# Gated layer of a transformer block: four output tiles by halves of the queries, four whole, with the last norm tile turned after two tiles

### What does this kernel compute?

```python
x = x + attention(layernorm(x))          # x: [8, 512, 256]
n = layernorm(x)
h = silu(n @ w1.T * w1_s) * (n @ w2.T * w2_s)   # gated layer, 256 -> 1024
h = gelu(h @ h1.T * h1_s)                # deep layer, 1024 -> 1024
h = gelu(h @ h2.T * h2_s)                # deep layer, 1024 -> 1024
x = x + h @ w3.T * w3_s                  # 1024 -> 256
```

### Which lines change?

The gated stage becomes 12 tiles. Tiles 0 to 3 are the first four feature tiles for the first half of the queries, tiles 4 to 7 the same features for the second half, and tiles 8 to 11 the last four features for all 512 queries, with gate and up in a bank each and an increment of `gated_done` after each bank. The whole tiles use matmuls, silu, product, cast and subtraction of 512 columns. The last norm tile's normalisation (`ln2_apply`) stands at the head of VectorE's gated stage instead of ahead of tile 2, its transposes ahead of tile 2 instead of tile 5, and its split after tile 2 instead of tile 4. The waits of the neighbouring stages are recounted.

```diff
-GATED = 2 * NH
+GATED = NH + NH // 2
+GATED_BANKS = 2 * NH
+
+def gated_tile_of(s):
+    if s < NH:
+        half = s // (NH // 2)
+        return half, s % (NH // 2), slice(half * HALF, (half + 1) * HALF)
+    return None, s - NH // 2, slice(0, SEQ)
...
             def gated_tile(r, s, general):
-                half, m = s // NH, s % NH
+                half, m, cols = gated_tile_of(s)
...
-                else:
+                elif s < NH:
                     pe.wait_ge(mul_done, GATED * r + s - 3)
-                if m == 0:
+                if s in (0, NH // 2):
                     pe.wait_ge(x2lo_done, NT * r + NT // 2 * (half + 1))
...
                 for u in range(2):
+                    if half is None:
+                        out = bank[DOWN_BANKS[2 * (s % 2) + u]][:, :]
+                        if s < NH + 2:
+                            pe.wait_ge(mul_done, GATED * r + s - NH + s - 3 + u)
+                        elif u == 0:
+                            pe.wait_ge(silu_done, GATED * r + s - 1)
+                        else:
+                            pe.wait_ge(mul_done, GATED * r + s - 1)
+                    else:
+                        out = bank[DOWN_BANKS[s % 4]][:, u * HALF:(u + 1) * HALF]
...
-                mm.then_inc(gated_done, 1)
+                    if half is None or u == 1:
+                        mm.then_inc(gated_done, 1)
...
             def deep_quarter(r, n, quarter, general):
-                        pe.wait_ge(mul_done, GATED * (r + 1) - 1 + n)
+                        pe.wait_ge((silu_done, mul_done)[n], GATED * (r + 1))
...
-                        pe.wait_ge(up_split, GATED * r + NH + kk + 1)
+                        pe.wait_ge(up_split, GATED * r + NH // 2 + kk + 1)
...
                     for s in range(GATED):
-                        if s == 5:
+                        if s == 2:
                             ln2_transposes(r - 1, NT - 1)
                         gated_tile(r, s, general)
...
             # ScalarE
                 for s in range(GATED):
...
+                    if half is None:
+                        act.wait_ge(gated_done, GATED_BANKS * r + NH + 2 * (s - NH) + 1)
+                        act.wait_ge(mul_done, GATED * r + (2 * s - NH - 2 if s < NH + 2 else s - 1))
+                        src, dst = bank[DOWN_BANKS[2 * (s % 2)]][:, :], silu[:, 2 * (s % 2):2 * (s % 2) + 2, :]\
+                            .rearrange("p s c -> p (s c)")
...
+                    nc.scalar.activation(dst, src, ACT.Silu, scale=scales[:, 0, m:m + 1]).then_inc(silu_done, 1)
                     if s:
                         up_hi(s - 1)
-                    if s == 4:
+                    if s == 2:
                         keep_x2hi(r, NT - 1)
...
             # VectorE
             def gated(r):
+                ln2_apply(r, NT - 1)
                 for s in range(GATED):
...
+                    nc.vector.scalar_tensor_tensor(a_act[:, m, cols], up, scales[:, 1, m:m + 1], gate,
+                                                   ALU.mult, ALU.mult).then_inc(mul_done, 1)
                     if s == 2:
-                        ln2_apply(r, NT - 1)
...
-                    if s == 4:
                         keep_x2lo(r, NT - 1)
```

More of the change, by code:

```diff
@@ L512, in _ @@
                     load_x1(r + 1)
-                sp.wait_ge(gated_done, GATED * (r + 1))
+                sp.wait_ge(gated_done, GATED_BANKS * (r + 1))
                 for slot in UP_SLOTS:
@@ L622, in scores @@
                 else:
-                    pe.wait_ge(mul_done, GATED * a - 2)
+                    pe.wait_ge(mul_done, GATED * a - 1)
                 lo = 0 if i else P
@@ L741, in gated_tile @@
                         pe.wait_ge(v_kept, 2 * NT * 2)
-                else:
+                elif s < NH:
                     pe.wait_ge(mul_done, GATED * r + s - 3)
-                if m == 0:
+                if s in (0, NH // 2):
                     pe.wait_ge(x2lo_done, NT * r + NT // 2 * (half + 1))
                 slot = UP_SLOTS[m // 2]
-                if half == 0 and m % 2 == 0:
+                if half != 1 and m % 2 == 0:
                     if r:
@@ L751, in gated_tile @@
                         pe.wait_ge(w_placed, SLOTS)
-                cols = slice(half * HALF, (half + 1) * HALF)
                 for u in range(2):
+                    if half is None:
[8 more added lines that the diff above has]
+                        out = bank[DOWN_BANKS[s % 4]][:, u * HALF:(u + 1) * HALF]
                     for kk in range(NF):
@@ L760, in gated_tile @@
                                 rhs = rhs.bitcast(F32)
-                            mm = nc.tensor.matmul(bank[DOWN_BANKS[s % 4]][:, u * HALF:(u + 1) * HALF],
-                                                  lhsT.bitcast(F32) if general else lhsT, rhs,
+                            mm = nc.tensor.matmul(out, lhsT.bitcast(F32) if general else lhsT, rhs,
                                                   start=(kk == 0 and part == 0), stop=(kk == NF - 1 and part == 1))
-                mm.then_inc(gated_done, 1)
+                    if half is None or u == 1:
+                        mm.then_inc(gated_done, 1)
             def deep_quarter(r, n, quarter, general):
@@ L1027, in gated @@
                 for s in range(GATED):
[L1028 to L1032, removed]
+                    half, m, cols = gated_tile_of(s)
+                    if half is None:
[3 more added lines that the diff above has]
+                            .rearrange("p s c -> p (s c)")
+                    else:
+                        act.wait_ge(gated_done, GATED_BANKS * r + s + 1)
+                        if s >= 4:
+                            act.wait_ge(mul_done, GATED * r + s - 3)
+                        src, dst = bank[DOWN_BANKS[s % 4]][:, 0:HALF], silu[:, s % 4, :]
+                    nc.scalar.activation(dst, src, ACT.Silu, scale=scales[:, 0, m:m + 1]).then_inc(silu_done, 1)
                     if s:
                         up_hi(s - 1)
-                    if s == 4:
+                    if s == 2:
                         keep_x2hi(r, NT - 1)
@@ L1254, in gated @@
             def gated(r):
+                ln2_apply(r, NT - 1)
                 for s in range(GATED):
-                    half, m = s // NH, s % NH
-                    if s == 2:
-                        ln2_apply(r, NT - 1)
[L1259 to L1262, removed]
-                    if s == 4:
+                    half, m, cols = gated_tile_of(s)
+                    dve.wait_ge(silu_done, GATED * r + s + 1)
+                    if half is None:
+                        dve.wait_ge(gated_done, GATED_BANKS * r + NH + 2 * (s - NH) + 2)
+                        gate = silu[:, 2 * (s % 2):2 * (s % 2) + 2, :].rearrange("p s c -> p (s c)")
+                        up = bank[DOWN_BANKS[2 * (s % 2) + 1]][:, :]
+                    else:
+                        gate, up = silu[:, s % 4, :], bank[DOWN_BANKS[s % 4]][:, HALF:SEQ]
+                    nc.vector.scalar_tensor_tensor(a_act[:, m, cols], up, scales[:, 1, m:m + 1], gate,
+                                                   ALU.mult, ALU.mult).then_inc(mul_done, 1)
+                    if s == 2:
                         keep_x2lo(r, NT - 1)
```

### Where does the old version spend its time?

The page is one execution under the profiler, slowest core; times in us unless marked ns, Lnnn a source line. Parts: engine busy times, 40 slices in busy tenths (PEclk is TensorE's granted clock), DMA queues, the critical chain, the costliest instruction groups (busy, mean ns, idle before and its releaser), DMA issues.

```text
span 1082.3 us, 21614 instructions
## 1 busy us (share of the span) xinstructions
PE 1050.4 (97%) x7602; PEld 878.4 (81%) x7602; DVE 643.6 (59%) x1988; ACT 718.1 (66%) x1776; POOL 450.8 (42%) x622
## 2 busy tenths in 40 slices
PE   6869999999999999999999999999999999999998
PEld 3547878898788977889778897889878898889887
DVE  5865576556765568556675566655576555556322
ACT  3966676955958658667586576785676955966422
POOL 5642463433624418235263254542463431532433
PEclk9889999999999999999999999999999999999999
DMA  8788569455565356555483654736556365432540
GB/s 317 288 281 247 172 206 307 127 180 176 193 180 156 122 188 228 147 156 175 135 264 107 195 166 136 244 98 196 175 166 189 109 181 179 123 109 76 179 136 21
DMA packets 112797, 190.16 MB, mean 176 GB/s; under 512 B 7216, under 2 KB 66864, under 8 KB 111664
## 3 DMA queue, kind: packets, MB, share of 16 engines
q1 hardware_dynamic: 112256, 182.45, 54.2%
q10 hardware_dynamic: 432, 6.29, 1.4%
HBM read 150.97 MB, written 45.09 MB: 181 GB/s over the span
## 4 chain that ended last, share of the span: by engine, by line
PE 79%; ACT 9%; DVE 5%; POOL 3%; issue 2%; DMA 1%; SPq 0%; ACTq 0%; POOLq 0%; DVEq 0%
PE bank L791 35%; PE bank L761 11%; PE bank L818 5%; PE bank L562 5%; PE bank L693 5%; ACT Sm L974 4%; PE bank L629 4%; PE bank L659 3%; PE bank L667 3%; DVE Sm L1177 2%; PE bank L593 2%; ACT L994 2%; PE bank L720 1%; POOL b_lo L1469 1%; PE bank L704 1%
## 5 line engine op out<-in xcount | busy, mean ns | idle before, releaser
L974 ACT ACTIVATE Sm<-Sm,smin 128x260 f32<-128x260 f32 (+2 forms) x512 | 241.3, 473 | 154.2 <-DVE smin L1177 153.7
L791 PE MATMUL bank<-b_hi,W 128*128 128x512 f32 x512 | 209.3, 409 | 0.0
L791 PE MATMUL bank<-a_hi,W 128*128 128x512 f32 x512 | 206.5, 403 | 0.1
L791 PE MATMUL bank<-b_lo,W 128*128 128x512 f32 x512 | 201.1, 393 | 0.0
L791 PE MATMUL bank<-a_lo,W 128*128 128x512 f32 x512 | 200.8, 392 | 0.0
L761 PE MATMUL bank<-x_hi,W 128*128 128x256 f32 x512 | 125.0, 286 | 0.0
L761 PE MATMUL bank<-x_lo,W 128*128 128x256 f32 x512 | 123.4, 283 | 0.0
L1478 POOL TENSOR_TENSOR a_lo<-a_act,a_hi 128x256 fp32r<-128x256 f32 x128 | 94.4, 741 | 61.8 <-ACT a_hi L1025 61.7
L1177 DVE CUSTOM_DVE_ANT_0 Sm<-bank,msk,gmin 128x256 f32<-128x256 f32 x256 | 108.2, 478 | 9.3 <-PE bank L629 7.0
L791 PEld LDWEIGHTS bank<-a_hi,W 128*128 128x128 f32 x512 | 96.4, 188 | 17.5 <-DVE a_act L1260 0.3
L791 PEld LDWEIGHTS bank<-a_lo,W 128*128 128x128 f32 x512 | 96.5, 188 | 17.0
(11 more groups left out here) (136 smaller groups left out, 2197.7 us busy)
## 6 DMA issues: line engine op xcount, KB each, us to landing
W<-w_scratch SPq DMA_DIRECT2D x168, 512.0 KB, 4.1
qk_scratch<-split SPq DMA_DIRECT2D x56, 512.0 KB, 4.1
Qs<-qk_scratch SPq DMA_DIRECT2D x112, 128.0 KB, 4.4
Ks<-qk_scratch SPq DMA_DIRECT2D x14, 1024.0 KB, 8.9
w_scratch<-in_ffn_w SPq DMA_DIRECT2D x22, 512.0 KB, 7.0
x_in<-in_x SPq DMA_DIRECT2D x8, 512.0 KB, 7.3
stage_a<-in_ffn_w ACTq DMA_DIRECT2D x2, 2048.0 KB, 9.5
x<-in_x SPq DMA_DIRECT2D x8, 512.0 KB, 3.9
```

The source lines that it names most:

```text
L791: mm = nc.tensor.matmul(bank[n % 2][:, :], lhsT.bitcast(F32) if general else lhsT, rhs, start=(kk == 0 and part == 0), stop=(kk == NH - 1 ...
L974: ex = nc.scalar.activation(row, row, ACT.Exp, bias=smin[:, r, c:c + 1], scale=-1.0, accum_out=rowsum[:, i % 2, col:col + 1])
```

### How long did it take before?

| | before |
|---|---|
| median of 3 runs | 1086.2 us (1084.67 to 1086.23) |
| profiled execution, its own time | 1084.15 us |
| its span in the trace | 1082.3 us |
| TensorE matmul busy | 1050.4 us (97%) |
| TensorE weight load busy | 878.4 us (81%) |
| VectorE busy | 643.6 us (59%) |
| ScalarE busy | 718.1 us (66%) |
| GpSimd busy | 450.8 us (42%) |
| matmuls of the gated layer (L761) | 125.0 + 123.4 us in 2 x 512 |
| granted TensorE clock, mean | 0.992 |

### What happened to the run time?

Change in run time: +0.55%.

The changed kernel takes 1091.61 us, the median of 5 runs (1090.55 to 1093.55), against 1086.23 us before (5 runs, 1084.67 to 1088.25). The ratio is 1.0055, 95% interval 1.0038 to 1.0072: slower by about half a per cent.

The account below looks back on a forecast made before the run. TensorE was taken to bound the kernel where the change acts. Per stage, 0.93 us of waiting less 0.41 us saved gave 0.52 us, times eight stages 4.2 us slower: 1090.4 us, range 1087.4 to 1092.8.

Parts of the forecast that it names:

- TensorE bounds the stage, so its gains and losses go to the end: Gated stage: TensorE's matmuls follow without a gap, so whatever it saves or waits reaches the end almost whole.
- 64 matmuls of 256 columns become 32 of 512 and save 0.41 us a stage: Gated stage's whole tiles: 7.68 us of matmuls become 7.27 us, a saving of 0.41 us a stage.
- The longer evictions have room: Gated stage's banks: two tiles of 3.6 us lie between a bank's writing and its reuse.
- The split sits behind the silu of tile 2 and ends 2.75 us after that tile begins, while tile 4 comes after 1.92 us: Norm's last tile: ScalarE's high part, then VectorE's subtraction take 2.75 us; TensorE reaches tile 4 in 1.92 us.
- TensorE stands for 0.83 us and needs about 0.1 us to start again: 0.93 us: Ahead of tile 4: a wait of 0.83 us plus about 0.1 us restart, 0.93 us lost a stage.
- Turning the tile sooner does not help: Norm's last tile: sooner transposes gain nothing, since the high part sits behind the silu of tile 2.
- Eight equal stages at 0.52 us: All gated stages: 0.93 us lost less 0.41 saved is 0.52 us each, times eight 4.2 us.
- The last stage's extra wait and slack elsewhere set against each other: Last stage may wait for the normalised tile; waits elsewhere may take up some loss; set against each other, unsized.

### Why was the prediction right in its mechanism, and which terms it had wrong?

The kernel is slower because TensorE now stands ahead of tile 4 of each gated stage until the low part of the norm's last tile is made. That costs 0.95 us in a regular stage (rounds two to six), and the whole tiles give back 0.42 us. With the wait alone taken away, by letting tiles 4 to 7 multiply the first half's columns again (their results for the second half are left out), the kernel took 1082.89 us, 3.2 us less than before; with the wait kept and no whole tiles it took 1094.57 us, 8.5 us more than before. The changed kernel, 1091.61 us against 1086.23, has both terms.

- **TensorE bounds the stage, so its gains and losses go to the end.** Right in the regular rounds. The period, from the first gated matmul of one stage to that of the next, grew from 129.90-129.93 to 130.45-130.47 us, by the sum of the two terms, 0.95 - 0.42; next to nothing was taken up later in the round.
- **64 matmuls of 256 columns become 32 of 512 and save 0.41 us a stage.** Right: with no wait at tile 4 the period fell from 129.92 to 129.50 us, 0.42. The start-to-start distance is 0.120 us for 256 columns and 0.227 for 512, so the columns of two halves cost 0.013 us more than one whole. The Trainium skill, "TensorE: Matmul & The Clock Gate", section "Back-to-back issue gap", states a gap of N / 2.4 + 2.5 ns at full clock for an isolated matmul, which it sets apart from a stream of weight loads and matmuls such as this one; by that form halving would cost 2.5 ns a pair and the change would save an estimated 0.08 us a stage. The measurement differs from it and decides.
- **The longer evictions have room.** Right: no bank made TensorE wait in the whole tiles, whose 28 starts from 243.66 to 249.78 us keep the pace of 0.227. The 3.6 us that the prediction gave for this are from one writing's start to the next; from the end of a bank's writing to its reuse there are 12 x 0.227 = 2.7 us.
- **The split sits behind the silu of tile 2 and ends 2.75 us after that tile begins, while tile 4 comes after 1.92 us.** The mechanism is right. The order on ScalarE is the program's: silu of tile 2 at 237.18, the cast of tile 1 at 237.55, the norm tile's cast only at 237.85, though its transposes had started at 235.81, before tile 2's matmuls. When only the split was moved ahead of that silu, the wait was gone in every regular stage and the kernel took 1084.19 us, 1.9 us less than before. The Trainium skill, "PSUM — Partial Sum Buffer", section "Engine vs sequencer instructions", says that the queues of ScalarE, VectorE and GpSimd are strictly first in, first out; the rows agree.
- **TensorE stands for 0.83 us and needs about 0.1 us to start again: 0.93 us.** The sum is near the measured 0.95 us, but by luck, as two sizes were off and cancel. From tile 2's start at 235.94 us the low part took 2.73 us, to 238.67, but tile 4 was due only after 2.00 us, at 237.94, and not after 1.92, as the first matmul behind the transposes is followed after 0.20 us instead of 0.12; so the low part was 0.73 us late, not 0.83. Starting again cost 0.15 + 0.07 = 0.22 us, not 0.1, a figure that no row of the kernel before showed. The 2.75 us came out near 2.73 by luck too: before, tile 4 began at 234.97 us and not at the 234.88 of the prediction, so the chain took 2.66 us there, and the transposes ahead of tile 2 now add 0.08.
- **"Turning the tile sooner does not help."** The rows bear it out for the change as it stands, where the turned tile lies ready while ScalarE works on tiles 1 and 2; no run moved the turn alone. With the split moved too, the sooner turn is what makes it possible: there the transposes started at 234.01 us and the cast at 234.88, ahead of tile 4 at 236.15.
- **Eight equal stages at 0.52 us.** Missed in the first: it lost 1.07 us of period, since TensorE's idle time ahead of tile 4 was 1.27 us instead of 0.73. There ScalarE's table load for the silu begins only at 104.10 us, 1.30 us after the first matmul, where in rounds two to seven it begins 0.45 us before it; so the first two silus run back to back from 105.40 and everything behind them is late. This is read from the timeline; no run moved the load.
- **The last stage's extra wait and slack elsewhere set against each other.** Missed: the two were far from equal. Ahead of the second to the seventh gated stage 4.6 us of value projection lie between the output projection and the stage, as from 229.23 to 233.79 us; ahead of the last one there is none, VectorE began to write the normalised tile 2.50 us after the stage's first matmul instead of 0.45, and the transposes waited 0.81 us for it, 0.99 us in starts. Only 0.25 us came back, ahead of the deep layer: its first matmul followed the last gated one after 0.41 us before and after 0.26 us now, where the pace alone is 0.12 and 0.23. From its first matmul to the last addition into the output the last round lost 1.28 us, which is 0.95 - 0.42 + 0.99 - 0.25 within 0.01.

These two misses make 0.54 and 0.74 us, and bring the sum from the forecast 4.2 us to 5.5, against the 5.57 us of the trace; the medians differ by 5.4 us. The forecast of 1090.4 us (1087.4 to 1092.8) held for the reason it gave, and was 1.2 us low through them.

TensorE's timeline before, with the start of tile 4 in the second gated stage:

```profile
234.97 0.28 PE L761 MATMUL bank<-x_hi,W 128*128 128x256 f32 x1
```

ScalarE's timeline of the first stage after the change, with the late table load:

```profile
104.10 1.28 ACT L1061 ACT_TABLE_LOAD   x1 [1.43 <-PE bank L783]
105.40 0.84 ACT L1061 ACTIVATE silu<-bank,scales 128x256 f32<-128x256 f32 x2
...
107.40 0.37 ACT L1021 CAST x_hi<-bank 128x256 fp32r<-128x256 f32 x1
```

TensorE's timeline of the last stage after the change, with both of its waits:

```profile
1005.16 0.28 PE L783 MATMUL bank<-x_lo,W 128*128 128x256 f32 x1
1006.24 0.41 PE L741 MATMUL bank<-consts,xn 128*128 128x128 f32 x2 [0.81 <-DVE xn L1245]
...
1009.29 0.36 PE L783 MATMUL bank<-x_hi,W 128*128 128x256 f32 x1 [0.73 <-DVE x_lo L1250]
```

TensorE's timeline at the end of the last gated stage, the last gated matmul and the first of the deep layer, before and then after the change:

```profile
1012.83 0.28 PE L761 MATMUL bank<-x_lo,W 128*128 128x256 f32 x1
1013.24 0.50 PE L791 MATMUL bank<-a_hi,W 128*128 128x512 f32 x1
```

```profile
1020.25 0.39 PE L783 MATMUL bank<-x_lo,W 128*128 128x512 f32 x1
1020.51 0.50 PE L813 MATMUL bank<-a_hi,W 128*128 128x512 f32 x1
```

### What carries over to other kernels?

When tiles are reordered so that an operand is wanted sooner, follow the operand's whole chain through every engine's order, and measure it from the event that both sides share: here the chain ended 2.73 us after tile 2 began, and the new order wanted it after 2.00. Moving the producer's first step (the turn) is not enough while a later step (the split) stays behind another tile's work: with both moved as in the change the kernel lost 5.4 us, and with the split one tile sooner still it gained 1.9 us. Cost the first and the last round by themselves, since what hides a table load or a short chain in the middle may be missing there.

### What did the runs show of the hardware?

These waits of TensorE cost more than the idle time that the profile gives for them: 0.73 us in the bracket was 0.95 us in starts, in each of the seven later stages. The profile counts idle time from the modelled end of the last matmul, 0.28 us after its start, while the next start would have come after 0.12; and the second matmul after the wait came after 0.19 us instead of 0.12. The granted clock was not touched by these waits: from 85 us, ahead of the first gated stage, to 1091 us after the change, as to 1082 us before, it was 1.00, the higher of its two levels (2.4 GHz).
